# First attention layer: the mask of missing edges made by GpSimd in two operations instead of by ScalarE in one

**Profiler page.** How to read it: one execution, slowest core, us unless ns; L and a number is a source line. 1 busy time by engine, 2 the same in 40 slices (tenths; PEclk the granted TensorE clock), 3 DMA queues, 4 the chain that set the end, 5 groups by cost and what they waited for, 6 DMA issues and landing times. The chain is left out here.

```text
span 4218.6 us, 100826 instructions
## 1 busy us (share of the span) xinstructions
PE 3879.4 (92%) x39024; PEld 3373.8 (80%) x39024; DVE 3088.3 (73%) x6318; ACT 2740.1 (65%) x5174; POOL 1534.0 (36%) x1251
## 2 busy tenths in 40 slices
PE   4999999999997798969999999996899999999998
PEld 3787887888886688859889898995788888888886
DVE  3887887887875676636666666664678888888887
ACT  3998998998995222223333333332789988888887
POOL 3334234234220121136666666664132133133121
PEclk9999999999998899989999999997999999999999
DMA  4323323323321111123333333333333343333330
GB/s 115 85 69 99 96 69 99 97 69 99 89 59 47 45 41 41 43 98 102 92 100 97 92 100 88 102 92 106 74 94 100 78 104 92 83 93 93 79 84 27
DMA packets 193548, 351.18 MB, mean 83 GB/s; under 512 B 29872, under 2 KB 135088, under 8 KB 193072
## 3 DMA queue, kind: packets, MB, share of 16 engines
q1 hardware_dynamic: 193072, 344.71, 29.7%
HBM read 202.00 MB, written 41.94 MB: 58 GB/s over the span
## 5 line engine op out<-in xcount | busy, mean ns | idle before, releaser
L787 DVE CUSTOM_DVE_ANT_0 l_probs<-l_scores,l_penalty 128x1024 f32<-128x1024 f32 x1024 | 1240.5, 1218 | 93.4 <-PE l_scores L621 49.9
L933 ACT ACTIVATE l_probs<-l_probs,l_row_min 128x1024 f32<-128x1024 f32 x1024 | 1189.5, 1162 | 61.8 <-DVE l_row_min L787 58.1
L642 PE MATMUL l_turned<-l_ident,l_probs 128*128 128x128 f32 x8192 | 1091.9, 276 | 79.7 <-ACT l_probs_t L758 76.9
L642 PEld LDWEIGHTS l_turned<-l_ident,l_probs 128*128 128x128 f32 x8192 | 926.0, 141 | 255.9 <-issue 130.0
L758 ACT COPY l_probs_t<-l_turned 128x512 f32<-128x512 f32 x1536 | 852.4, 592 | 59.2 <-PE l_turned L642 56.7
L621 PE MATMUL l_scores<-l_k_stack,l_q_stack 96*128 96x512 f32 x2048 | 702.5, 431 | 41.9 <-DMA l_q_stack<-l_probs 22.4
L1420 POOL TENSOR_SCALAR l_penalty<-l_adj 128x1024 f32<-128x1024 int32 x128 | 467.4, 3652 | 287.6 <-DVE l_row_min L1589 279.8
L661 PE MATMUL l_summed<-l_probs_t,l_values 128*32 128x128 f32 x16384 | 500.3, 274 | 1.5 <-ACT l_probs_t L758 1.5
L758 DVE COPY l_probs_t<-l_turned 128x512 f32<-128x512 f32 x512 | 352.1, 688 | 171.4 <-PE l_turned L642 168.8
L1550 ACT ACTIVATE l_probs<-l_probs,l_row_min 128x1024 f32<-128x1024 f32 x128 | 147.4, 1151 | 496.8 <-DVE l_row_min L1589 496.8
L661 PEld LDWEIGHTS l_summed<-l_probs_t,l_values 128*32 128x32 f32 x16384 | 431.6, 110 | 44.4 <-issue 42.5
(11 more groups left out here) (209 smaller groups left out, 7822.3 us busy)
## 6 DMA issues: line engine op xcount, KB each, us to landing
l_penalty<-adj SPq DMA_DIRECT2D x128, 512.0 KB, 3.6
l_adj<-adj SPq DMA_DIRECT2D x128, 512.0 KB, 3.8
l_k_stack<-l_part_high SPq DMA_DIRECT2D x256, 128.0 KB, 2.4
l_q_stack<-l_part_high SPq DMA_DIRECT2D x240, 128.0 KB, 2.4
l_k_stack<-l_part_low SPq DMA_DIRECT2D x128, 128.0 KB, 2.4
l_x_in<-after SPq DMA_DIRECT2D x16, 1024.0 KB, 6.7
after<-l_result SPq DMA_DIRECT2D x128, 128.0 KB, 3.8
l_q_stack<-l_part_low SPq DMA_DIRECT2D x120, 128.0 KB, 2.4
```

The lines of the kernel that those rows point to most:

```text
L642: op = nc.tensor.transpose(turned[half % 2][:, j * P:(j + 1) * P], probs[:, item % RING, k * P:(k + 1) * P], ident[:])
L787: nc.vector.tensor_tensor_reduce(out=probs[:, item % RING, :], in0=scores[item % 2][:], in1=penalty[:, tile, :], scale=1.0, scalar=3.0e38, ...
L933: nc.scalar.activation(probs[:, item % RING, :], probs[:, item % RING, :], ACT.Exp, bias=row_min[:, head:head + 1], scale=-1.0, accum_out= ...
```

**Starting point.**

| what | value |
|---|---|
| time, median of 3 runs | 4227.01 us (4220.86 to 4228.03) |
| profiled execution | 4220.46 us, span 4218.6 us |
| TensorE matmul (PE) | 3879.4 us busy, 92% of the span |
| VectorE (DVE) | 3088.3 us, 73% |
| ScalarE (ACT) | 2740.1 us, 65% |
| GpSimd (POOL) | 1534.0 us, 36% |
| mean granted TensorE clock | 0.972 of full speed |

**Task.**

```python
adjf = adj_matrix.astype(jnp.float32)
bias = jnp.where(adj_matrix > 0, 0.1 * edge_attr_matrix * adjf, -jnp.inf)[:, None]
scores = jnp.einsum('bhqd,bhkd->bhqk', q, k) / np.sqrt(HD) + bias
attn = jax.nn.softmax(scores, axis=-1)
out = jnp.einsum('bhqk,bhkd->bhqd', attn, v)
```

**Patch.** In the first layer the mask (1e28 where an edge is missing, 0 where there is one) was one ScalarE activation: ReLU of 1e28 - 1e28 x adjacency. Now GpSimd makes it after the square: the minimum of the adjacency and 1, less 1 (0 or -1), and then that times -1e28, plus 0. The tile of the constant and its fill are removed with the activation.

```diff
         if pre_norm:
-            edge, mask = m.sb("edge", [P, SEQ]), m.sb("mask", [P, 1])
-            fill(nc, mask[:], MASK, tag + "_mask")
+            edge = m.sb("edge", [P, SEQ])
...
-        s_normed = m.sem("normed")
+        s_normed, s_absent = m.sem("normed"), m.sem("absent")
...
                         pool.wait_ge(s_squared, n + 1)
+
+                        nc.gpsimd.tensor_scalar(penalty[:, t, :], adj, 1.0, 1.0, ALU.min,
+                                                ALU.subtract).then_inc(s_absent, 1)
+                        pool.wait_ge(s_absent, n + 1)
+                        nc.gpsimd.tensor_scalar(penalty[:, t, :], penalty[:, t, :], -MASK, 0.0, ALU.mult,
+                                                ALU.add).then_inc(s_mask, 1)
                         pool.wait_ge(s_mask, n + 1)
                         nc.gpsimd.tensor_tensor(penalty[:, t, :], penalty[:, t, :], edge[:],
                                                 ALU.subtract).then_inc(s_penalty, 1)
...
-                def make_mask(n):
-                    if n is None or not pre_norm:
-                        return
-                    t = n % TILES
-                    act.wait_ge(s_value, n + 1)
-                    nc.scalar.activation(penalty[:, t, :], penalty[:, t, :].bitcast(I32), ACT.Relu,
-                                         bias=mask[:], scale=-MASK).then_inc(s_mask, 1)
-
                 for p in passes:
...
                     round_side(second_work(p))
-                    make_mask(penalty_tile(p - 1))
```

**Estimate beforehand.** TensorE was taken as the nearest bound, not full, idling behind ScalarE's mask. 25 us over seven batches plus at most a few in the start-up, taken as 30 us, gave 4197 us, 8 in 10 between 4168 and 4220.

**Effect.** New time over old: 0.9955, so close to no change.

The changed kernel takes 4207.71 us (median of 5 runs, 4199.49 to 4211.12), the kernel before 4227.01 us (5 runs): a ratio of 0.9955, 95% interval 0.9944 to 0.9967, or 19.3 us less. In the profiled executions it is 4203.52 us (span 4201.7 us) against 4220.46 us, 17 us less; what follows divides up these 17 us, which belong to one execution of each kernel.

The account below looks back on a forecast made before the run.

Parts of the forecast that it names:

- The cap by TensorE's share: First layer, steps with masks: TensorE's busy share rises only to that without masks, 3.6 us a batch, 25 over seven.
- GpSimd ends no later than now: GpSimd, each mask: two new operations, 2.1 to 4.7 us together, fit into the 5.2 us it waited for ScalarE's mask.
- the first batch's eight masks give at most a few us: Start-up: the first batch's eight masks run there, so moving them off ScalarE gains at most a few us.
- About 25 + 5 forecast: Whole gain, taken as 30 us: 25 over seven batches in the loop, the rest from the first batch's start-up masks.
- The way to the other side: GpSimd needs 7.4 us instead of 5.2, late output-bias rows stall VectorE: about 4315 us; slower in any way 0.09.

**Why the prediction was right, and where it was too large.**

The forecast was 4197 us, 30 us less; measured were 4207.71 us, 19.3 us less. Direction and range held. The mechanism held in part, and the size came near partly by luck: a good part of the gain came from things that the prediction did not have in it.

**Main cause of the gain: ScalarE's time at the end of a pass.** That this time counts, and that the gain as a whole does not come without it, is shown: with only this much ScalarE time put back into the changed kernel (two activations, 1.26 us a pass, read by nobody), it took 4224.66 us, as long as before (ratio 1.0001, 0.9987 to 1.0015). If all of the gain came from GpSimd, which waited for nobody in that run, it would have stayed; allowing for the granted clock of all runs, an estimated 15 of 18 us went. The forecast path is that the mask puts off the copy out of PSUM that frees a bank for TensorE's next transposes. Count a batch in 16 steps, each from the start of one pass's weighted sum on TensorE to that of the next; steps 10 to 15, 0 and 1 hold a mask. By this pace the path is at work in two of the eight: steps 11 and 1 took 9.59 and 9.56 us before, 9.19 and 9.18 after, and 9.74 and 9.72 with ScalarE's time put back; TensorE's wait for the copy in step 1 was 0.36 us, none, and 0.50 us. That is 5.5 us over the seven batches, the part of the gain that is shown to go by the forecast path. In steps 13 and 15 the mask stood in time that ScalarE now spends waiting for TensorE, and they are 9.19 and 9.18 us in both kernels.

**The largest single gain, step 0, is VectorE's.** The prediction left out that GpSimd and VectorE hold each other up. VectorE's copy of the inverse of the row sums takes 0.29 us alone and up to 2.07 us when it starts beside a GpSimd operation; the subtraction for the low part of the heads, 0.42 us, was never held in the seven batches before and takes up to 2.09 us now. Before, GpSimd's subtraction waited for ScalarE's mask and so started just ahead of the copy. In step 0 the copy was held by 1.77 us and now by 0.42, and the step went from 11.52 to 10.16 us; less the hold it is 9.75 and 9.74 us. It is 9.76 us with the mask made by GpSimd in one operation and 9.75 us with only the first batch's masks on ScalarE, so in these four kernels the hold accounts for the whole difference. In step 14 the copy is held 0.46 us and the subtraction 0.21 us longer, and it takes 0.55 us more. Together the two gained 5.7 us over the seven batches, though the held time as a whole went up, from 27.2 to 32.4 us. That held time counts was also shown with a reciprocal that takes 1.74 us every time in place of the copy: step 0, where the held copy and its reciprocal had taken 2.25 us, shrank by 0.60 us, and steps 4, 6 and 8, in which nothing was held, grew by about 1.2 us. Without the hold the mask would count in step 0 too: with ScalarE's time put back and the copy held by only 0.19 us it takes 10.4 us.

The page "SBUF — State Buffer" of the Trainium skill, section "Who interferes with whom", says that VectorE and GpSimd share one pair of ports as an exclusive lock, and that a VectorE instruction contends for it with GpSimd in a two-port mode, which a copy can enter, or with two SBUF inputs against a GpSimd instruction that reads SBUF. The traces agree: just the copy and the two-input subtraction are held, the copy until GpSimd's operation ends (382.29 against 382.13 us), and the reciprocal with one input in SBUF is not. That the copy ran in a two-port mode no trace shows directly.

**The cap by TensorE's share: near in size, and that was luck in part.** The prediction took eight steps of 80 us down to 76 us, the busy share of the stretch without masks, 3.6 us a batch. The steps with masks sum to 83.6 us before and 81.2 us after, 2.5 us less; over the seven batches 17.6 us where 25 were forecast. Of these, an estimated 5 us are TensorE's clock, which fell to 1.2 GHz in three steps of the loop in the execution before and in one after; the prediction read the clock (0.98 against 1.00) and gave it no term. The premise was wrong in part: the steps with masks are longer not only by masks, and without them they still take 10.1 us on average against 8.9 us of steps 3 to 9. And a part of the gain in step 1 is given back in step 2, where ScalarE waits longer for DMAs that still read its buffer (2.42 instead of 1.96 us).

**"GpSimd ends no later than now" and "the first batch's eight masks give at most a few us": the wrong steps.** The two operations were priced right: forecast 2.1 to 4.7 us, measured 3.64 + 1.07 = 4.71 us, which fits into the 5.2 us that GpSimd had waited on average. But the average doesn't hold in the start-up, where the last two tiles of the first batch had waited 1.60 and 1.18 us. GpSimd works in order, the layer norm's deviations behind the eighth tile start 5.4 us later, and VectorE waited 5.2 us for them, where it had not waited before. The first weighted sum came 1.9 us early and the ninth 2.9 us late. With the mask made by one operation of 1.05 us instead, the ninth pass was 2.4 us early. About 25 + 5 forecast became 17.6 in the loop, -2.9 at its start and 2.2 after it, in code that did not change. The way to the other side, both operations at 3.69 us, did not come about; no wait of VectorE for the rows with the output bias is to be seen in the loop.

Open: by which steps the rest of ScalarE's price comes about, since in the profiled execution with its time put back steps 12, 14 and 0 together kept 1.0 of the 1.25 us a batch that they had gained, and step 10 grew while TensorE's clock fell in it in three batches; how the 6.2 us of steps 10 and 12 divide up between the mask, the held time and, in step 10, the clock; and what the start-up's loss is worth in the end, since with the first batch's masks back on ScalarE the total stayed at a ratio of 0.9953.

**What to carry to other kernels.**

Price a freed engine step by step, and count the steps by the engine that is the bound: the same 1.14 us were worth 0.4 us in two passes of a batch, nothing in two, and lay hidden behind another wait in a third. A mark on the freed engine itself, right behind the operation that goes, moves whether or not anything else does. Work moved to GpSimd is free only while its queue has slack, which has to be looked up for the start-up by itself and not as an average, and while VectorE has no copy or two-input operation that meets it. When an engine gets earlier, look for the next wait on a transfer: there a part of the gain is given back. Before single executions are compared to a few microseconds, count where TensorE's clock fell in each.

**What the runs showed of the hardware.**

- GpSimd's time on one input of 128x1024 int32 depends on the pair of operations: multiply and add 1.05 us, minimum and subtract 3.64 us, compare and multiply 3.69 us. The mask as one multiply and add costs 1.05 us instead of 4.71.
- VectorE's reciprocal takes 0.19 us for 8 elements a partition and 1.74 us for 256, while a copy of 256 takes 0.29 us.
- That copy takes up to 2.07 us, and a two-input subtraction of 0.42 us up to 2.09 us, when it starts beside a GpSimd operation; the profile shows it as a longer duration and not as a wait.
- TensorE's granted clock fell to half (1.2 GHz) in one to seven steps of the first layer's loop, in single executions of five kernels; eight transposes then took 1.94 us instead of 1.04.
